# Four unread 512-column matmuls per step, instead of one, in the rank loop of a graph kernel's sort

**Profile.** One profiled execution on the slowest core, in us unless ns is written; L12 is line 12 of the kernel. 1 busy time (PEld: TensorE's weight loads), 2 busy tenths in 40 slices (PEclk: granted clock), 3 DMA queues, 4 the chain that ended last, 5 costly groups with the idle time before them and its releaser, 6 DMA issues. The chain is left out here.

```text
span 6533.4 us, 130407 instructions
## 1 busy us (share of the span) xinstructions
PE 4992.8 (76%) x23246; PEld 2910.2 (45%) x23247; DVE 5560.0 (85%) x13086; ACT 4324.3 (66%) x19265; POOL 3956.5 (61%) x3547
## 2 busy tenths in 40 slices
PE   3797799933888888998877888889898645566652
PEld 2574355511444444444463444444444435555552
DVE  9899988832999999999857999999999547777777
ACT  5476799821899999999837999999999430000001
POOL 0588877785666666666405666666665017777774
PEclk9999999966999999999989999999999877777775
DMA  0252000032555555555515555555556024444443
GB/s 13 55 79 31 1 2 2 2 55 61 149 138 139 140 139 139 139 140 139 98 42 144 140 140 139 139 142 140 139 140 129 23 68 128 126 125 127 126 127 73
DMA packets 397652, 656.25 MB, mean 100 GB/s; under 512 B 141767, under 2 KB 259461, under 8 KB 397044
## 3 DMA queue, kind: packets, MB, share of 16 engines
q0 software_dynamic: 185888, 481.62, 29.1%
q1 hardware_dynamic: 211540, 172.59, 11.0%
HBM read 617.73 MB, written 33.88 MB: 100 GB/s over the span
## 5 line engine op out<-in xcount | busy, mean ns | idle before, releaser
L1273 POOL DMA_INDIRECT feat_area<-xl_table,feat_area x1856 | 2008.9, 1082 | 1471.7 <-PE bank L1347 668.7
L1424 ACT ACTIVATE feat_area<-feat_area 128x130 f32<-128x130 f32 x5568 | 1643.6, 297 | 218.6 <-DVE feat_area L1477 215.3
L1334 PE MATMUL bank<-node_area,feat_area 128*128 x3712 | 1467.4, 518 | 338.9 <-DVE feat_area L1469 173.0
L1408 ACT ACTIVATE feat_area<-feat_area 128x128 f32<-128x128 f32 x4640 | 1442.3, 387 | 31.7 <-issue 31.7
L1347 PE MATMUL bank<-feat_area 128*128 128x390 f32 x3712 | 1403.6, 500 | 35.1 <-ACT feat_area L1408 17.2
L635 POOL DMA_INDIRECT rec_by_dst<-feat_area,gather_col x800 | 1050.6, 1313 | 243.7 <-issue 237.3
L1857 POOL DMA_INDIRECT feat_area<-kv_table,feat_area x832 | 828.3, 996 | 559.6 <-DMA feat_area<-gather_src 306.3
L1334 PEld LDWEIGHTS bank<-node_area,feat_area 128*128 128x128 f32 x3712 | 633.0, 190 | 987.4 <-issue 728.1
L1424 ACT ACTIVATION_READ_ACCUMULATOR feat_area<-feat_area 128x1 f32 x5568 | 1040.9, 187 | 0.0
L1347 PEld LDWEIGHTS bank<-feat_area 128*128 128x128 f32 x3712 | 667.8, 190 | 601.9 <-issue 186.5
L1469 DVE TENSOR_TENSOR feat_area<-bank,feat_area 128x780 f32<-128x780 f32 x928 | 888.4, 957 | 23.3 <-DMA feat_area<-xl_table,feat_area 21.0
(11 more groups left out here) (320 smaller groups left out, 6840.9 us busy)
## 6 DMA issues: line engine op xcount, KB each, us to landing
feat_area<-lo_slot SPq DMA_DIRECT2D x464, 128.0 KB, 3.3
feat_area<-xl_table,feat_area POOLq DMA_INDIRECT x1856, 3.4
feat_area<-lo_slot_src SPq DMA_DIRECT2D x208, 128.0 KB, 3.1
node_area<-lo_edge SPq DMA_DIRECT2D x100, 256.0 KB
xl_table<-feat_area SPq DMA_DIRECT2D x98, 195.0 KB, 2.2
feat_area<-kv_table,feat_area POOLq DMA_INDIRECT x832, 3.0
rec_by_dst<-feat_area,gather_col POOLq DMA_INDIRECT x800
feat_area<-gates SPq DMA_DIRECT2D x348, 32.0 KB
```

Source lines behind the costliest of these rows:

```text
L1273: pool.indirect_dma_start(ring[:, at:at + HE], None, k.xl, bass.IndirectOffsetOnAxis(ap=index[s // CG][:, n:n + 1], axis=0)).then_inc(gath ...
L1334: last = nc.tensor.matmul(pair[s % 2][:, u, 0:HE], pick[s // 2 % 2][:, c:c + P], k.node[:, ds(columns[0], HE)], start=True, stop=True)
L1408: last = nc.scalar.activation(row[:, 0:D], row[:, 0:D], ACT.Copy, scale=row[:, D:D + 1])
L1424: last = nc.scalar.activation(at, at, ACT.Copy, accum_out=score[s // CG][:, to:to + 1])
```

**Timings so far.**

| what | value |
|---|---|
| time, median of 3 runs | 6542.43 us (6535.39 to 6544.72) |
| profiled execution, its own time | 6535.28 us |
| span of that profile | 6533.4 us |
| granted TensorE clock, mean | 0.915 |
| busy: PE, DVE, ACT, POOL | 76%, 85%, 66%, 61% |
| rank loop in the span | about 219 to 562 us |
| first and last edge record write on GpSimd (L635) | 280.3 and 1573.1 us |

**Computes.**

```python
edge_index = jnp.stack([src, dst])
h = jnp.maximum(_layernorm(x, axis=-1), 0.0)
x = x + _L0_gnn_ref(h, edge_index, ...)   # two GATv2 layers (3 heads of 128), batch norms
h = jnp.maximum(_layernorm(x, axis=-1), 0.0)
x = x + _L1_gnn_ref(h, edge_index, ...)   # attention, 8 heads, softmax over each node's edges
```

**Change tried.** The loop around L521 runs five times instead of two. Each of these matmuls starts the bank anew (`start=True`), so only the last one's result is read; before, one of two was unread, now four of five are.

```diff
@@ match_keys, TensorE
                 h = R * j + s
                 if later(h, 2):
                     pe.wait_ge(earlier_set, h - 1)
-                for _ in range(2):
+                for _ in range(5):
                     nc.tensor.matmul(match[s % 2], eye, off, start=True, stop=True)
                 for u in range(HALF):
                     keys = oh_loT[s % 4][:, u * P:(u + 1) * P]
```

**Predicted.** TensorE was taken to pace the rank loop, and the next block to wait for the later of two strands, GpSimd's writes or the table stage; 6542 + 49 = 6591 us, 6566 to 6630 in 8 of 10.

**Effect.** Run time stayed within half a per cent, up by 0.43%.

The changed kernel takes 6570.33 us, the median of 8 runs (6564.88 to 6578.72), beside 6543.57 us for the kernel before in 8 runs (6535.39 to 6545.97). The ratio is 1.0043 with a 95% interval of 1.0033 to 1.0054: 27 us slower, clear of noise. The profiled execution took 6569.47 us, and its span is 6567.6 us, 34.2 us above that of before.

A forecast was written before the change was run, and what follows sets the result against it.

The forecast's parts named there:

- table stage starts later: Table stage behind the rank loop: the loop grows by 128 us, so the stage starts at 1532 instead of 1404.
- stage takes less time, since the writes end during it: Table stage: 2.9 us a tile beside GpSimd's writes, 1.43 without; about 15 of 49 before 1574, other 34 take 49 us.
- slack that this strand had before the writes' end: Strand of rank loop and table stage: last table copy ends at 1544.9, GpSimd's writes at 1574.3, so 29 us of slack.
- from the end of the later strand to the next block: End of the block: next block's VectorE work starts 5.7 us after GpSimd's last write; table end 1623 gives 1629.
- next block starts later: Block after the two strands: starts at 1629 instead of 1580, 49 us later, with nothing behind it changed.
- 0.66 us less a little slack between instructions, say 0.64 us: Rank loop's step, paced by TensorE: three more matmuls at 0.22 us each, 128 us over 200 steps.
- I leave its end at 1574: GpSimd's record writes, the strand ending last before the change: their end was taken to stay at 1574 us.
- The strongest way out that the forecast named: Rank loop: TensorE's step hides waits on VectorE, loop grows by less than 35 us, time some 6546 us, not slower.

**Why the prediction was right or wrong.**

The forecast was 6591 us, in a range of 6566 to 6630, and the kernel took 6570: slower as forecast, inside the range, but near its low end. The forecast saw two strands side by side in the sort's block, GpSimd's edge record writes, and the other engines' rank loop with the stages behind it up to the first layer's tables; the next block waits for both. It put the next block 49 us later; it came 31 us later.

The main cause of the measured outcome: three more matmuls of 512 columns really cost TensorE 127.5 us in the rank loop (the loop lasted 319.1 and 446.6 us when the edge record writes were left out of both kernels, and the whole kernels were then 128 us apart), and the side-by-side strand of GpSimd's writes hides or pays back all but 27 us of it. The account, from the two traces with the writes in:

| term | forecast, us | measured, us |
|---|---|---|
| table stage starts later | +128 | +106.3 (1404.1 to 1510.4) |
| stage takes less time, since the writes end during it | −50 | −42.7 |
| slack that this strand had before the writes' end, 1544.9 to 1574.3 | −29.4 | −29.4 |
| from the end of the later strand to the next block, 2.7 instead of 5.7 | 0 | −3.0 |
| next block starts later | +49 | +31.2 |

The mechanism was right: two strands, slack on the one that the change lengthens, and a table stage that runs at twice the speed without the writes. That the writes slow the stage was read from the second layer, which might have differed otherwise; with the writes left out, the first layer's tile fell from 2.9 to 1.49 us, which shows it.

Two sizes were off, both on the same side. The first is the step's growth, "0.66 us less a little slack between instructions, say 0.64 us". It was 0.56 in the steady state and 0.53 over the loop (106/200). What is missing is not slack between TensorE's instructions: without the writes the growth is the full 127.5 us. It is time that TensorE already lost to the writes before the change, 22 us (the loop took 341.2 us with them and 319.1 without), and that the longer step gives back all but half a microsecond of. The forecast took its step from one in which TensorE looked busy without a break. But 10 us of the loop were idle time of the matmul row in other steps, which it passed over, and the rest was in records that look busy: the smooth step of 1.68 us took 1.60 once the writes were left out.

The 22 us are of two kinds. About 10 us are in steps where VectorE's key columns (L576) were slow beside a write. About 13 us are in 12 steps where the key columns took their usual time, but the result of TensorE's own look-up (L551) reached VectorE late, up to 3.95 us, and TensorE then waited for VectorE (behind the longest of them the granted clock was at the lower level, 1.2 of 2.4 GHz, for a while: 0.83 on average from 300 to 320 us); in the changed kernel's loop there is one such step (2.67 us instead of 2.24, at 336 us). Both kinds go away with the writes; why a write makes a look-up late stays open. With one matmul per step instead of two the loop stayed at 342.6 us: less work for TensorE brought nothing while the writes ran, although a lower granted clock (0.96 instead of 0.99) may have cost up to 10 us of the 42 saved. Starting 22 us sooner than forecast, the table stage does 7.5 more of its tiles in the slow period, and the forecast's own sum comes out 11 us less.

The second is "I leave its end at 1574". GpSimd's last write started 15.3 us sooner, at 1557.8 us. Between 225 and 560 us the median write fell from 1364 to 1178 ns, and 188 instead of 177 writes had started by 560 us; at 1.18 + 0.30 = 1.48 us each these 11 are 16 us, about what the last write gained. The writes and VectorE's key columns collided less often: 96 of 161 key columns between 281 and 560 us began 0.5 to 1.0 us after a write's start, where they are slow, and 8 of 125 in the changed kernel. The sum loses another 8 us by that. The strongest way out that the forecast named, a step that hides waits on VectorE, was there too, but it took 22 us off the loop's 128 and not the 93 that it would have needed.

**What to carry to other kernels.**

Work added to a strand that runs beside another costs its growth, less the slack, less what the stages behind it gain by running when the other strand is over; work out the three apart, from the same stage's rate with and without its neighbour. An engine that looks busy without a break in one step may still lose time in others, and behind the modelled ends of its records; part of what is added to it is then free. Take the growth from the whole loop and its waits, not from one smooth step, and do not add the waits of an engine's two rows. When one engine's pace changes, the neighbour it used to meet in each step changes pace as well.

**What the runs showed of the hardware.**

In the rank loop VectorE and GpSimd slowed each other. These are lines of the kernel before in the rank loop's timeline, a meeting and a miss:

```profile
401.35 1.37 POOL L635 DMA_INDIRECT rec_by_dst<-feat_area,gather_col  x1 [0.31 <-issue]
...
402.24 0.58 DVE L576 TENSOR_SCALAR node_area<-node_area,part_f 128x512 f16<-128x512 f16 x1
```
```profile
407.51 0.35 DVE L576 TENSOR_SCALAR node_area<-node_area,part_f 128x512 f16<-128x512 f16 x1
407.86 1.18 POOL L635 DMA_INDIRECT rec_by_dst<-feat_area,gather_col  x1 [0.30 <-issue]
```

When L576 started late inside a write it took 0.58 us and the write 1.37; apart, they took 0.35 and 1.18. Not every overlap cost: in the changed kernel L576 took 0.35 us at 402.56 us inside a write that began at 402.18. What counted was how long after the write's start it began: in the kernel before it took 0.48 to 0.74 us on average when that was 0.5 to 1.0 us, and 0.35 us when it was under 0.5. In this stretch the two met in one step after another, and a write and its pause (1.37 + 0.31 us) lasted just as long as a step (1.68 us). Over the loop L576 averaged 463 ns before and 351 ns with the writes left out. The Trainium skill ("SBUF — State Buffer", section "SBUF: two separate sides") says that VectorE in a two-port mode and GpSimd take turns at a shared pair of ports, which one holds for a whole instruction. The direction agrees; if it is the ports, the overlap at 402.56 us, which cost nothing, says that the write does not hold them for the whole of its recorded span. Which mode L576 ran in, no run here shows.

In the sort's next stage, where VectorE scans 800 columns at a time (L731, L734), the loss was GpSimd's alone. Lines of the kernel before, window of 570 to 715 us, busy time and mean, and L731 with the writes left out (545 to 700 us):

```profile
L635 POOL DMA_INDIRECT rec_by_dst<-feat_area,gather_col x51 | 130.8, 2564 | 15.5 <-issue 15.5
L731 DVE TENSOR_TENSOR_SCAN feat_area<-feat_area 125x800 f32<-125x800 f32 x48 | 90.5, 1884 | 1.7
```
```profile
L731 DVE TENSOR_TENSOR_SCAN feat_area<-feat_area 125x800 f32<-125x800 f32 x49 | 92.3, 1884 | 1.7
```

A write took 2564 ns there on average instead of 1180, and the scan took 1884 ns with the writes and without.

Writes of small records (1632 packets and 0.11 MB in the 75 us from 1425 on) more than doubled the landing time of the table's stores, 5.2 against 2.3 us, while the DMA engines were busy for a mean share of 0.32 of their time. The Trainium skill ("DMA: Bandwidth & Descriptors", section "Queues, rings and completion order") says that each DMA engine goes round its queues packet by packet. The direction agrees; why such small packets cost a store 3 us was not tried and stays open.
